# Head of a two-graph attention kernel: aggregated row statistics, transposes between two weight-product blocks, an fp32r bias scalar, and two stores issued by ScalarE

**Profiler page.** One profiled execution on the slowest core, in us unless ns is written; L12 is line 12 of the kernel. 1 busy time (PEld: TensorE's weight loads), 2 busy tenths in 40 slices (PEclk: granted clock), 3 DMA queues, 4 the chain that ended last, 5 costly groups with the idle time before them and its releaser, 6 DMA issues.

```text
span 76.3 us, 1225 instructions; the slowest of 8 cores (75.5 to 76.3 us)
## 1 busy us (share of the span) xinstructions
PE 71.4 (94%) x432; PEld 63.9 (84%) x432; DVE 57.1 (75%) x171; ACT 31.4 (41%) x60; POOL 25.8 (34%) x29
## 2 busy tenths in 40 slices
PE   4996899999999999999999999999999999999950
PEld 4995897898887899999888789998888788899940
DVE  0098448999889917999877999498998978984460
ACT  0600356378797709002569884000055051405400
POOL 4016000058996000000599999300600000217400
PEclk9999999999999999999999999999999999999999
DMA  0793989876698997410000000000000000000563
GB/s 20 260 170 136 316 276 234 337 147 108 156 262 308 374 360 219 203 47 9 0 0 0 4 0 0 0 0 0 0 0 9 0 0 0 0 4 0 206 236 108
DMA packets 3174, 8.60 MB, mean 113 GB/s; under 512 B 352, under 2 KB 992, under 8 KB 2784
## 3 DMA queue, kind: packets, MB, share of 16 engines
q1 hardware_dynamic: 2880, 8.00, 34.4%
q10 hardware_dynamic: 288, 0.52, 2.1%
HBM read 7.48 MB, written 1.05 MB: 112 GB/s over the span
## 4 chain that ended last, share of the span: by engine, by line
PE 86%; DMA 8%; POOL 1%; issue 1%; DVE 1%; POOLq 0%
PE ps L679 80%; DMA wq_sb<-wq_cols 8%; PE ps L686 3%; PE ps L697 1%; DVE x L669 1%; POOL ident L245 0%; PE ps L878 0%; POOL ones L241 0%; PE ps L852 0%; PE ps L848 0%; POOL ident L242 0%; PE ps L844 0%; POOLq L245 0%; POOL neg_half L243 0%; POOLq L987 0%
## 5 line engine op out<-in xcount | busy, mean ns | idle before, releaser
L218 POOL TENSOR_TENSOR rstd<-ve,neg_half 128x4 f32<-128x4 f32 x3 | 3.5, 1178 | 26.0 <-DVE ve L413 26.0
L234 POOL TENSOR_TENSOR adj_in<-adj_in,mask_all 128x512 f32<-128x512 f32 x8 | 10.1, 1298 | 1.0 <-DVE xn L433 1.0
L679 PE MATMUL ps<-vl,Ph 128*128 128x256 f32 x32 | 7.9, 281 | 0.0
L679 PE MATMUL ps<-vh,Ph 128*128 128x258 f32 x32 | 7.9, 282 | 0.0
L239 POOL TENSOR_TENSOR x<-sv,x 128x256 f32<-128x256 f32 x4 | 3.0, 740 | 13.6 <-ACT sv L327 13.5
L857 PE MATMUL ps<-ones 128*128 128x128 f32 x30 | 6.0, 390 | 1.0 <-POOL ones L241 1.0
L857 PEld LDWEIGHTS ps<-ones 128*128 128x128 f32 x30 | 5.8, 301 | 1.0 <-POOL ones L241 1.0
L471 DVE TENSOR_TENSOR ps<-ps,adjT_in 128x512 f32<-128x512 f32 x8 | 5.5, 696 | 1.4 <-ACT ps L301 1.4
L679 PE MATMUL ps<-hTh,sTh 128*128 128x512 f32 x16 | 6.5, 404 | 0.0
L679 PE MATMUL ps<-hTl,sTh 128*128 128x512 f32 x16 | 6.3, 396 | 0.0
L301 ACT ACTIVATE ps<-ps,e_row 128x512 f32<-128x512 f32 x8 | 5.3, 664 | 2.1 <-PE ps L679 1.9
(11 more groups left out here) (150 smaller groups left out, 200.8 us busy)
## 6 DMA issues: line engine op xcount, KB each, us to landing
adj_in<-adj SPq DMA_DIRECT2D x2, 1024.0 KB, 17.7
adjT_in<-adjT SPq DMA_DIRECT2D x2, 512.0 KB, 8.7
adjT_in<-adjT SPq DMA_DIRECT2D x1, 1024.0 KB, 19.3
x_in<-x SPq DMA_DIRECT2D x1, 512.0 KB, 4.9
wqkT_sb<-wqkT SPq DMA_DIRECT2D x1, 512.0 KB, 5.8
mask_all<-nodemask SPq DMA_DIRECT2D x2, 256.0 KB, 17.0
out<-x SPq DMA_DIRECT2D x2, 256.0 KB, 2.3
out<-x SPq DMA_DIRECT2D x4, 128.0 KB, 2.0
```

Source lines behind the costliest of these rows:

```text
L218: nc.gpsimd.tensor_tensor(rstd[:], ve[:], neg_half[:], ALU.pow).then_inc(rstd_sem, 1)
L234: nc.gpsimd.tensor_tensor(adj_t, adj_t, mask_all[n.number][:], ALU.mult).then_inc(adjm_ready, 1)
L679: mm = nc.tensor.matmul(out_ap, stationary, moving, start=begins and i == 0, stop=ends and i == len(pairs) - 1)
```

**Starting point.**

| what | value |
|---|---|
| median of 2 runs | 78.07 us (77.95 to 78.19) |
| the profiled execution's own time | 78.08 us |
| its span, slowest core | 76.3 us (the cores: 75.5 to 76.3) |
| granted TensorE clock, mean by core | 0.994 to 1.000 |
| TensorE busy | 71.4 us, 94% of the span |
| VectorE, ScalarE, GpSimd busy | 57.1, 31.4, 25.8 us |
| waits of TensorE that the trace lists | 1.0 us for the constant of ones, 0.9 us for wq_sb's DMA |
| chain that ended last | TensorE 86%, DMA 8% (all of it wq_sb<-wq_cols) |
| wq_sb's DMA on the chain | 6.16 us, until 7.82 us |
| last VectorE operation on the chain | from 73.50 us, 0.48 us |
| the stores of 128 KB | 2.0 us from issue to landing (median of 4) |

**Task.**

```python
h = relu(layernorm(x))                       # rows of 256
q = h @ Wq.T + bq; k = h @ Wk.T + bk; v = h @ Wv.T + bv
w = adj * exp(q @ k.T)
x = x + (w / w.sum(axis=2, keepdims=True)) @ v
h = relu(layernorm(x))
q, k = split(h @ Wqk); v = h @ Wv1
w = inv_scale * mask * rowsum(q * (adj @ (k * mask)))
x = x + softmax(w over nodes)[:, :, None] * v
```

**Modification.** Four things are edited. The row statistics of the first graph use one aggregate operation per tile (mean and variance together) instead of five small operations on the moments of a half, and the negated mean is made beside the variance. ScalarE normalises two of the first graph's four tiles instead of one, each in two steps: it subtracts the mean, then scales by the inverse root; VectorE normalises the other two. TensorE's order in the head becomes M0 block 0, second score bias, transposes, M0 block 1, bias scalar; the projection of the first graph takes M0 by its row blocks, so that its first half needs M0 block 0 alone. The bias scalar is split into an fp32r high and low part and summed over partitions with one fp32r matmul of two columns instead of one fp32 column. The last two stores of the second graph are issued by ScalarE's queue instead of SyncE's.

```diff
+        bqbk_parts = sb("bqbk_parts", [P, 2], F32R)
...
-        DVE_XN1 = T - 1
+        DVE_XN1 = T // 2
+        DVE_TILES1, ACT_TILES1 = TILES1[0::2], TILES1[1::2]
...
-            for tiles in slice(0, 2), slice(2, 3), slice(3, 4):
-                sp.wait_ge(y_by_dve, tiles.stop)
-                stores = store(second, tiles)
+            sp.wait_ge(y_by_dve, 2)
+            stores = store(second, slice(0, 2))
             sp.wait_ge(stored, stores * DMA)
+            sp.wait_ge(stored_by_act, 2 * DMA)
...
-            normalise1(first, TILES1[3])
-            for k in range(KD):
+            def centre_first(t, half):
+                act.wait_ge(neg_mean1_ready, half + 1)
+                nc.scalar.activation(xn[:, t], x_in[0][:, t], ACT.Identity, bias=neg_mean1[:, t:t + 1]
+                                     ).then_inc(xc_ready, 1)
+
+            def scale_first(t, half):
+                act.wait_ge(rstd1_half, half + 1)
+                act.wait_ge(xc_ready, half + 1)
+                nc.scalar.activation(xn[:, t], xn[:, t], ACT.Copy, scale=rstd1[:, t:t + 1]).then_inc(xn_by_act, 1)
+
+            def M0_high(k):
                 act.wait_ge(m0_psum, k + 1)
                 nc.scalar.activation(M0h[:, k], ps[:, BANK_M0 + k, 0:D], ACT.Identity).then_inc(m0h_ready, 1)
+
+            for half, t in enumerate(ACT_TILES1):
+                centre_first(t, half)
+                scale_first(t, half)
+            M0_high(0)
             hT_high(first, 0)
+            M0_high(1)
             hT_high(first, 1)
...
+            for t in range(2, T):
+                act.wait_ge(y_by_dve, t + 1)
+                nc.scalar.dma_start(out_rows[1, :, t:t + 1], x1[1][:, t:t + 1]).then_inc(stored_by_act, DMA)
...
+            def row_statistics1(half, tiles):
+                for t in range(tiles.start, tiles.stop):
+                    stats(first, t)
+                for t in range(tiles.start, tiles.stop):
+                    dve.wait_ge(stats1, 2 * half + 1 + t - tiles.start)
+                    nc.vector.bn_aggr(mean_var1[:, t], st1[:, t]).then_inc(mean_var1_ready, 1)
+                dve.wait_ge(mean_var1_ready, 2 * half + 2)
+                nc.vector.tensor_scalar(ve1[:, tiles], mean_var1[:, tiles, 1], LN_EPS, None, ALU.add
+                                        ).then_inc(var1_half, 1)
+                nc.vector.tensor_scalar(neg_mean1[:, tiles], mean_var1[:, tiles, 0], -1.0, None, ALU.mult
+                                        ).then_inc(neg_mean1_ready, 1)
...
-                nc.vector.tensor_scalar(e_row[:, tiles], ps[:, banks, D], bqbk, None, ALU.add).then_inc(e_ready, 1)
+                nc.vector.tensor_scalar(e_row[:, tiles], ps[:, banks, D], bqbk_high, bqbk_low, ALU.add, ALU.add
+                                        ).then_inc(e_ready, 1)
...
+            M0_low(0)
+            dve.wait_ge(bqbk_ready, 3)
+            nc.vector.tensor_tensor(bqbk_parts[:, 1:2], bqbk_col[:], f32(bqbk_parts[:, 0:1]), ALU.subtract
+                                    ).then_inc(bqbk_ready, 1)
             hT_low(first, 0)
+            M0_low(1)
             hT_low(first, 1)
...
-            for k in range(KD):
+            def M0_block(k):
                 accumulate(ps[:, BANK_M0 + k, 0:D + 1],
                            [(wk_rows[:, q, k * P:(k + 1) * P], wq_bq[:, q]) for q in range(KD)]).then_inc(m0_psum, 1)
+
+            M0_block(0)
+            score_bias(1)
             pe.wait_ge(const_ready, 3)
             transpose_first_h()
-            score_bias(1)
-            pe.wait_ge(bqbk_ready, 2)
-            nc.tensor.matmul(ps[:, BANK_BIAS, KD:KD + 1], ones[:], bqbk_col[:], start=True, stop=True
+            M0_block(1)
+            pe.wait_ge(bqbk_ready, 4)
+            nc.tensor.matmul(ps[:, BANK_BIAS, KD:KD + 2], ones[:].bitcast(F32R), bqbk_parts[:], start=True, stop=True
                              ).then_inc(bias_psum, 1)
...
+            def project_first_s():
+                (hh, hl), bank = hT[0], BANK_SPROJ[0]
+                for q in range(KD):
+                    pe.wait_ge(hTh_ready, q + 1)
+                    pe.wait_ge(m0_ready, q + 1)
+                    for k in range(KD):
+                        cols = slice(k * P, (k + 1) * P)
+                        accumulate(ps[:, bank + k], [(M0h[:, q, cols], hh[:, q]), (M0l[:, q, cols], hh[:, q])],
+                                   begins=q == 0, ends=False)
+                pe.wait_ge(hTl_ready, 2)
+                for k in range(KD):
+                    cols = slice(k * P, (k + 1) * P)
+                    accumulate(ps[:, bank + k], [(M0h[:, q, cols], hl[:, q]) for q in range(KD)], begins=False
+                               ).then_inc(sT_psum, 1)
...
-            pe.wait_ge(m0_ready, KD)
-            project_s(first)
+            project_first_s()
```

More of the change, by code:

```diff
@@ L96, in graph_layers_kernel @@
         W1h, W1l = sb("W1h", [P, KD, D], F32R), sb("W1l", [P, KD, D], F32R)
-        bias_cols = sb("bias_cols", [P, KD + 1])
-        sbias, bqbk = bias_cols[:, 0:KD], bias_cols[:, KD:KD + 1]
+        bias_cols = sb("bias_cols", [P, KD + 2])
+        sbias, bqbk_high, bqbk_low = bias_cols[:, 0:KD], bias_cols[:, KD:KD + 1], bias_cols[:, KD + 1:KD + 2]
         x_in = [sb(f"x_in{i}", [P, T, D]) for i in range(B)]
@@ L120, in graph_layers_kernel @@
         rstd1, rstd2 = sb("rstd1", [P, T]), sb("rstd2", [P, T])
-        mean1 = sb("mean1", [P, T])
+        mean_var1, neg_mean1 = sb("mean_var1", [P, T, 2]), sb("neg_mean1", [P, T])
         nmr1, nmr2 = sb("nmr1", [P, T]), sb("nmr2", [P, T])
@@ L148, in graph_layers_kernel @@
         var1_half, rstd1_half = sem("var1_half"), sem("rstd1_half")
-        rstd1_ready, nmr1_ready, mean1_ready = sem("rstd1_ready"), sem("nmr1_ready"), sem("mean1_ready")
+        rstd1_ready, nmr1_ready = sem("rstd1_ready"), sem("nmr1_ready")
+        mean_var1_ready, neg_mean1_ready, xc_ready = sem("mean_var1_ready"), sem("neg_mean1_ready"), sem("xc_ready")
         xn_by_pool = sem("xn_by_pool")
@@ L170, in graph_layers_kernel @@
         y_by_pool, y_by_dve, stored = sem("y_by_pool"), sem("y_by_dve"), sem("stored")
+        stored_by_act = sem("stored_by_act")
         X_PARTS, HALVES, TILES1 = (slice(0, 2), slice(2, 4)), (1, 0), (2, 3, 0, 1)
-        DVE_XN1 = T - 1
+        DVE_XN1 = T // 2
+        DVE_TILES1, ACT_TILES1 = TILES1[0::2], TILES1[1::2]
         ACT_XN2 = T // 2
@@ L249, in _ @@
             power(ve1, rstd1, var1, 1, rstd1_ready)
-            pool.wait_ge(nmr1_ready, 2)
+            pool.wait_ge(nmr1_ready, 1)
             for t in range(ACT_XN1_SECOND, T):
@@ L273, in normalise1 @@
             def normalise1(n, t):
-                act.wait_ge(nmr1_ready, n.count(1, 1))
+                act.wait_ge(nmr1_ready, 1)
                 nc.scalar.activation(xn[:, t], x_in[n.number][:, t], ACT.Identity, bias=nmr1[:, t:t + 1],
@@ L414, in variance @@
                                                op0=ALU.mult, op1=ALU.add).then_inc(var_sem, 1)
-            def variance1_half(half, tiles):
-                variance(st1[:, tiles], mom1[:, :, tiles], ve1[:, tiles], stats1, 2 * half + 2, moments1, 4 * half, var1_half)
+            def row_statistics1(half, tiles):
[9 more added lines that the diff above has]
+                                        ).then_inc(neg_mean1_ready, 1)
             def variance1_second():
-                variance(st1[:], mom1[:], ve1[:], stats1, 2 * T, moments1, 8, var1)
+                variance(st1[:], mom1[:], ve1[:], stats1, 2 * T, moments1, 0, var1)
             def variance2(n):
@@ L551, in normalise_first @@
             def normalise_first(t):
-                nc.vector.tensor_scalar(xn[:, t], x_in[0][:, t], mean1[:, t:t + 1], rstd1[:, t:t + 1],
-                                        ALU.subtract, ALU.mult).then_inc(xn_by_dve, 1)
+                nc.vector.tensor_scalar(xn[:, t], x_in[0][:, t], neg_mean1[:, t:t + 1], rstd1[:, t:t + 1],
+                                        ALU.add, ALU.mult).then_inc(xn_by_dve, 1)
             for half, part in enumerate(HALVES):
-                tiles = X_PARTS[part]
                 dve.wait_ge(x_landed[0][part], DMA)
[L558 to L570, removed]
+                row_statistics1(half, X_PARTS[part])
+            for half, t in enumerate(DVE_TILES1):
+                dve.wait_ge(rstd1_half, half + 1)
+                dve.wait_ge(neg_mean1_ready, half + 1)
+                normalise_first(t)
             dve.wait_ge(wq_landed, DMA)
@@ L576, in _, with M0_low @@
                                            in1=bqbk_1[:], op0=ALU.mult, op1=ALU.add).then_inc(bqbk_ready, 1)
-            for k in range(KD):
+            dve.wait_ge(bqbk_ready, 2)
+            nc.vector.tensor_copy(bqbk_parts[:, 0:1], bqbk_col[:]).then_inc(bqbk_ready, 1)
+            def M0_low(k):
                 dve.wait_ge(m0h_ready, k + 1)
@@ L588, in _ @@
             dve.wait_ge(bias_psum, 1)
```

(37 more changed lines are left out.)

**Effect.** New time over old: 1.0057, so slower.

The changed kernel is slower: 78.36 us (median of 24 runs) against 77.93 us (23 runs), ratio 1.0057, 95% interval 1.0041 to 1.0072, or some 0.44 us. In some executions the granted clock of a core or of a whole die is lower (0.83 to 0.98) and the time longer; the ratios leave these executions out, and a profile with such a core is read from another core. The profiled execution took 78.26 us.

What follows compares the result with a forecast made beforehand. TensorE was taken to bound the kernel; about 0.2 us from its new order and under 0.1 us from the last stores sum to 0.2 to 0.3 us, giving 77.8 us, range 77.4 to 78.15 us.

Steps and rivals of the forecast that it cites:

- The row statistics and the split of the normalised rows move nothing at the end: VectorE and ScalarE in the head: this work ends ahead of the weights or the transposes, so it moves nothing.
- Under 0.1 us for the last stores: End of the kernel: the last store still waits for the last VectorE operation, only its queue differs; under 0.1 us gained.
- the sum: Whole kernel: about 0.2 us from TensorE's order plus under 0.1 us from the last stores, 0.2 to 0.3 us.
- TensorE's new order: Head: bias product falls from 0.22 us to about half, projection starts near 11.65 instead of 11.85 us, 0.2 us gained.
- just in time: Projection's first four matmuls run to 12.6 us; ScalarE's evictions, 0.38 and 0.55 us, end near 12.5, so they fit.
- The other side, 78.3 us: Head: block 1's evictions delay the second transposed half, TensorE waits, VectorE's dense stretch starts 0.3 us later; no separate chance.

**Why the prediction was wrong.**

The main cause of the 0.44 us: the change makes VectorE's program four operations shorter, which moves the last fetch of its instructions, one 8 KB packet over the DMA engines, from 67 us, where no data moves, to 72 us, into the last stores, and these land later. It is shown from both sides by the tail, the time from the start of the last VectorE operation to the end of the span (mean of the eight cores). Six idle memsets more on VectorE, in the changed kernel, brought the fetch back to 67 us, the tail from 3.28 to 2.89 us and the time to 0.998 of the kernel before. Four memsets less on VectorE, in the kernel before and with nothing of the change, moved it to 72 us and cost 0.63 us. The trace does not name the engine that the packet is for; that it is VectorE follows from the six memsets, which changed no other engine's program.

- *The row statistics and the split of the normalised rows move nothing at the end.* This is the step that failed: it put the edit of VectorE's program at nothing. For the path of data it is true, the rows are ready ahead of the transposes; but it counted what the operations take and not how many there are. In all seven kernels the last fetch starts at 66.7 to 68.0 us where VectorE has 171 or 173 operations and at 71.4 to 72.7 us where it has 167 (one core, whose chain was 1.7 us longer, has it at 69.7 us). It is no matter of proportion: two operations more than before brought the fetch about 0.1 us further ahead of the last VectorE operation, four fewer put it some 5 us later. Which instruction sets it off was not found.
- *Under 0.1 us for the last stores, since only the queue is another.* Of the queue it is true: ScalarE's stores put alone into the kernel before lengthen the tail by 0.08 us, 0.06 of it because SyncE now waits for two semaphores (0.44 us from the last landing to the end instead of 0.38). That the stores stay as long as they were is what did not hold: with the fetch among them the tail grew from 2.83 to 3.28 us, 0.45 us where the sum had under 0.1. Putting them back on SyncE, with the fetch left where it was, made the tail longer still, 3.57 us.
- *TensorE's new order (block 0 of the weight product M0, a score bias, the transposes, block 1, the bias product, then the projection) brings 0.2 us, all of it because the projection starts earlier.* The sum is near, and that is luck, as two misses cancel. By the timeline the projection's first matmul starts 3.59 us after the first weight matmul instead of 3.99 us, so it gains 0.40 us: from the start of the bias product to that matmul go 0.22 us instead of 0.47. The next step gives 0.22 us back. What is left is 0.17 us, by the chain from the first weight matmul to the last VectorE operation, 65.46 us against 65.63. With the fetch out of the way and the stores on SyncE this reaches the end: 0.18 us faster than before.
- *While TensorE runs the projection's first four matmuls, ScalarE copies block 1 and the second half of the transposed rows out of PSUM just in time.* The copies end when the prediction said, near 12.5 us, but TensorE, which started earlier, is there first and waits. In the timeline of the changed kernel (start us, us, engine, line, operation; in brackets the idle time before) the second half's copy runs from 11.86 to 12.45 us, while TensorE starts the last of the first four matmuls at 12.20 and the next at 12.57 us:

```profile
11.41 0.49 PE L711 MATMUL ps<-hTh,M0h 128*128 128x512 f32 x1
...
11.58 0.39 ACT L351 ACTIVATE M0h<-ps 128x256 fp32r<-128x256 f32 x1 [0.38 <-PE ps L711]
...
11.86 0.59 ACT L290 ACTIVATE hTh<-ps 128x512 fp32r<-128x512 f32 x1
...
12.20 0.40 PE L711 MATMUL ps<-hTh,M0l 128*128 128x512 f32 x1
...
12.54 0.19 PEld L711 LDWEIGHTS ps<-hTh,M0h 128*128 128x128 f32 x1 [0.38 <-ACT hTh L290]
12.57 0.47 PE L711 MATMUL ps<-hTh,M0h 128*128 128x512 f32 x1
```

  In their run these matmuls start 0.23 to 0.24 us apart, so 0.37 us is a hole of 0.14 us; the first matmul behind it is followed after 0.31 us, as the first of the projection is in both kernels, which makes 0.22 us in all.
- *The other side, 78.3 us, by TensorE waiting there and VectorE falling behind.* The time was near, the way another: the wait cost 0.22 us, less than the earlier start had gained, and VectorE's later work held up nothing, as the chain to its last operation is shorter.

How the fetch holds up the stores can be read from the traces. Where it stands among them it takes up to 1.84 us instead of at most 0.59 us, and the tail follows it: of the sixteen cores of the two kernels with SyncE's stores and a late fetch (the changed one with the stores put back, and the one before with four memsets moved), those three whose fetch took under 0.9 us have tails of 2.86 to 3.28 us, those five over 1.6 us have 3.59 to 3.99 us. Two things happen. First, one part of a store is late: the records hold sixteen landing signals for each store. For the third of the kernel's six stores, counted by sixteens as they arrive, the last signal comes 0.23 to 1.30 us after the fifteenth on each of the 24 cores with a late fetch, and at most 0.10 us after it, for any store, on the 32 cores with an early one. Second, SyncE's issue waits: on 18 of these 24 cores one issue takes 0.61 to 1.72 us instead of 0.33, and each time it ends 0.12 to 0.14 us after the fetch does. The first comes without the second on five cores of the changed kernel, and their tails are still 2.96 to 3.57 us, against 2.84 to 2.96 us with the six memsets. Meanwhile the DMA falls to 14 to 41 GB/s, which is about what one of 16 engines carries when all together move 350 (22 GB/s, an estimate). Why the packet itself takes so long there is not shown.

The Trainium skill, in "Runtime: NRT & Kernel Launch", section "Instruction fetch mechanics", says that an engine's sequencer fetches its next block of instructions over a DMA queue of its own while it executes the current one, in blocks of 16 KiB, and that the cost is mostly hidden. The trace agrees that fetches run on queues apart from the data's (q14 and q8, against q1 and q10); whether q14 is VectorE's alone it does not show. The packet is 8 KB here, and the cost was not hidden, 0.63 us, once the packet stood among stores that end the kernel; the measurement decides.

The Trainium skill, in "DMA: Bandwidth & Descriptors", section "Queues, rings and completion order", says that SyncE's and ScalarE's queues are rings on the same DMA engines, which take turns between queues by packets. With the fetch at 67 us the runs agree in that another queue neither saved nor cost the stores much beyond the second wait, 2.91 us against 2.83; with the fetch among the stores the tail was shorter with ScalarE's queue, 3.28 us against 3.57, as ScalarE's own issues stayed at 0.35 us.

**What to carry to other kernels.**

Where a kernel ends in stores, look in the DMA view at when the instruction queues move their packets, before and after every change that adds or takes instructions, wherever it acts: here four operations fewer at 0.8 us cost 0.6 us behind 72 us. If a fetch lands among the last stores, try a few idle instructions in the same engine's program, placed where it waits anyway: six moved it away here. And if a small change loses time, first split it at the last operation of the chain: the chain here was shorter by 0.17 us, and the loss was all behind it.

**What the runs showed of the hardware that was not expected.**

- A fetch of 8 KB of instructions took 0.31 to 0.59 us at 67 us, with no data on the DMA engines, and 0.41 to 1.84 us beside the last stores. One of a store's sixteen landing signals then came 0.23 to 1.30 us after the others, and SyncE's issue of one store took up to 1.72 us instead of 0.33 and ended 0.12 to 0.14 us after the fetch.
- A wait for a second semaphore at the end of SyncE's program, one long reached, costs 0.06 us on every core, 0.44 us from landing to end instead of 0.38.
